# Mamba and experts on one core: token mix and norm two batches ahead, softplus through one PSUM bank, one link of a chain per step

**Trace summary.** One profiled execution on the slowest core, in us unless ns is written; L12 is line 12 of the kernel. 1 busy time (PEld: TensorE's weight loads), 2 busy tenths in 40 slices (PEclk: granted clock), 3 DMA queues, 4 the chain that ended last, 5 costly groups with the idle time before them and its releaser, 6 DMA issues. The chain is left out here.

```text
span 2651.3 us, 17362 instructions
## 1 busy us (share of the span) xinstructions
PE 2239.5 (84%) x5348; PEld 973.1 (37%) x5348; DVE 1656.4 (62%) x2007; ACT 789.7 (30%) x1162; POOL 1249.3 (47%) x544
## 2 busy tenths in 40 slices
PE   6763879878987987986997796979899999889999
PEld 2320424423333342442433332434344444334443
DVE  2476477676767757767777787663339999832000
ACT  2442343343344334334324433321330000301211
POOL 0579558766856865865776788730000000600000
PEclk8877879989988998997999998989999999999999
DMA  4323212222322322332233233200100000566321
GB/s 169 112 85 113 98 61 91 96 87 81 104 83 72 97 98 65 91 108 72 77 106 85 78 93 102 87 24 1 40 0 0 0 0 0 214 247 241 119 79 56
DMA packets 104304, 227.48 MB, mean 86 GB/s; under 512 B 14416, under 2 KB 25480, under 8 KB 97312
## 3 DMA queue, kind: packets, MB, share of 16 engines
q1 hardware_dynamic: 99376, 200.30, 23.4%
q10 hardware_dynamic: 2304, 16.78, 1.5%
q0 software_dynamic: 2544, 9.44, 0.9%
HBM read 201.83 MB, written 24.64 MB: 85 GB/s over the span
## 5 line engine op out<-in xcount | busy, mean ns | idle before, releaser
L327 POOL TENSOR_TENSOR h<-h,c_row 128x1024 f32<-128x1024 f32 x256 | 603.0, 2356 | 440.3 <-DVE h L770 440.0
L321 POOL TENSOR_TENSOR h<-du,b_row 128x1024 f32<-128x1024 f32 x256 | 611.1, 2387 | 80.2 <-DVE du L763 57.1
L770 DVE TENSOR_TENSOR_SCAN h<-ps,h 128x512 f32<-128x512 f32 x512 | 607.7, 1209 | 37.5 <-POOL h L321 35.3
L476 PE MATMUL ps<-h,ident 128*128 128x512 f32 x768 | 425.9, 685 | 194.3 <-POOL h L327 156.0
L353 ACT ACTIVATE ps<-delta,a_neg 128x512 f32<-128x512 f32 x512 | 352.0, 690 | 595.0 <-DVE h L770 594.2
L476 PEld LDWEIGHTS ps<-h,ident 128*128 128x128 f32 x768 | 153.1, 210 | 417.2 <-POOL h L327 254.2
L476 PE MATMUL ps<-m_act,down_w 128*128 128x512 f32 x512 | 251.1, 614 | 14.7 <-DVE m_act L802 14.7
L476 PE MATMUL ps<-mx,up_w 128*128 128x512 f32 x512 | 243.5, 598 | 16.1 <-DVE m_act L795 16.1
L1488 POOL MEMSET base_f<- 128x128 f32 x1 | 0.2, 206 | 520.0 <-POOLq L1025 520.0
L795 DVE SCALAR_TENSOR_TENSOR m_act<-m_act,ps 128x512 f32<-128x512 f32 x160 | 108.4, 678 | 217.7 <-ACT m_act L439 217.6
L439 ACT ACTIVATE m_act<-ps 128x512 f32<-128x512 f32 x160 | 95.5, 597 | 306.5 <-PE ps L476 306.5
(11 more groups left out here) (195 smaller groups left out, 2701.3 us busy)
## 6 DMA issues: line engine op xcount, KB each, us to landing
b_row<-bc_dram SPq DMA_DIRECT2D x256, 256.0 KB, 3.1
c_row<-bc_dram SPq DMA_DIRECT2D x256, 256.0 KB, 3.1
tw<-in_tw_dram SPq DMA_DIRECT2D x16, 1024.0 KB, 12.9
own_w<-mixed ACTq DMA_DIRECT2D x16, 1024.0 KB, 8.5
tw<-own_w SPq DMA_DIRECT2D x16, 1024.0 KB, 7.9
x_in<-in_x_dram SPq DMA_DIRECT2D x15, 1024.0 KB, 5.9
out_dram<-x_in POOLq DMA_DIRECT2D x8, 512.0 KB, 7.5
part_w<-base_part POOLq DMA_DIRECT2D x6, 512.0 KB, 5.3
```

The source lines that it names most:

```text
L321: nc.gpsimd.tensor_tensor(h[:, k % TILES], du[:, 2 * half:2 * half + 2, :], spread_over(b_row[:, k % 2, :], 2), ALU.mult)\
L327: nc.gpsimd.tensor_tensor(h[:, k % TILES], h[:, k % TILES], spread_over(c_row[:, k % 2, :], 2), ALU.mult)\
L476: return nc.tensor.matmul(o, w, x, start=first, stop=last)
L770: V.tensor_tensor_scan(v, ps[:, 2 + i, :], v, 0.0, ALU.mult, ALU.add).then_inc(scan_vector.sem, 1)
```

**Old kernel.**

- time, median of 3 (lowest to highest): 2662.09 us (2658.05 to 2664.52)
- profiled execution: its own time, its span: 2653.09 us, 2651.3 us
- TensorE matmul busy: 2239.5 us (84%), 5348 instructions
- VectorE busy: 1656.4 us (62%), 2007 instructions
- ScalarE busy: 789.7 us (30%), 1162 instructions
- GpSimd busy: 1249.3 us (47%), 544 instructions
- GpSimd idle ahead of `h<-h,c_row` (line 327): 440.3 us, nearly all released by the scan (line 770)
- mean granted TensorE clock: 0.922 of full speed

**Task.**

```python
h = einsum('bhid,oi,od->bho', x, weighted_sum, weight)        # token mix
# Mamba on layernorm(h), d_inner 512, 16 states
x_in, z = split(h @ W_in)
u = silu(conv4(x_in) + conv_b)
dt, Bm, Cm = split(u @ W_xproj)
delta = softplus(dt @ W_dt + b_dt)                            # = max(v, 0) + ln(1 + exp(-|v|))
state = exp(delta * A) * state + (delta * u) * Bm             # scan over the tokens
y = (sum(state * Cm) + D_skip * u) * silu(z)
h = h + y @ W_out
# experts on layernorm(h): 4 shared blocks and 16 experts, 4 of them chosen by token
h = h + sum(combine * (silu(up) @ down)) + silu(h @ shared_up) @ shared_down
```

**Modification.** The token mix and the norm of the Mamba input leave `prep` and become `norm(n, k)` at steps 9 to 15, run for batch r + 2 instead of r + 1; the first two batches are done ahead of the loop, the second between the steps of `prep(0, k)`. `prep` now begins with the projections at k = 0, takes banks 4, 6 and 7 in turn, and its links mostly stand one step apart. The step-size matmul has the bias as one more row of its weights; it is computed once for `|v|` and once again for `max(v, 0)`, all through bank 4. Routing uses bank 5 alone and its links move by one or two steps; two pairs of expert steps stand at k = 20 and 25 (before: 14 and 23). On TensorE the sums stand first in a step, as before, and prep and norm now stand ahead of routing and experts. VectorE's second `du` moves from step 3 to step 8. The diff is cut to its core: removed bodies stand in the listing above, and routing links that only changed their k are left out.

```diff
...
-    PREP_END = 15
-    TURN_AT = 16
...
-    moe_at = [14 + (9 * j) // 10 for j in range(MOE)] + [KSTEP, KSTEP + 1]
+    PREP_END = 16
+    TURN_AT = 17
+    X_BANKS, Z_BANKS = (4, 6, 7, 4), (6, 7, 6, 7)
+    moe_at = [14 + j - (j >= 7) - (j >= 13) for j in range(MOE)] + [KSTEP, KSTEP + 1]
...
+                (taps[:], a["taps"]), (tap_b[:], a["tap_b"]), (xd[XD:XD + 1, :], a["ones"]), (d_skip[:], a["d_skip"]),
...
-                (w_dt[2 * NS:XD, :], a["w_dt"]),
+                (w_dt[2 * NS:XD + 1, :], a["w_dt"]),
...
             load_x(1, 0)
+            load_x(1, 1)
+            load_x(2, 0)
...
-                    if k == 4 and r + 1 < B:
-                        load_x(r + 1, 1)
-                    if k == 8 and r + 2 < B:
-                        load_x(r + 2, 0)
-                    if k == 8 and r + 2 == B:
...
+                    if k == 11 and r + 2 < B:
+                        load_x(r + 2, 1)
+                    if k == 16 and r + 3 < B:
+                        load_x(r + 3, 0)
+                    if k == 16 and r + 3 == B:
+                        sp.wait_ge(norm_tensor.sem, norm_tensor.at(B - 1, "tok"))
                         for dst, name in ((qkv_w, "qkv_w"), (o_w, "o_w")):
                             sp.dma_start(dst, a[name].rearrange("(c p) o -> p c o", p=P)).then_inc(proj_loaded, 16)
-                    if k == 17 and r + 1 < B:
+                    if k == 14 and r + 1 < B:
                         store_rows(r + 1)
...
+                        act.wait_ge(prep_vector.sem, prep_vector.at(r, f"delta{2 * half + 1}"))
...
+            def norm(n, k):
+                if k == 12:
+                    act.wait_ge(norm_tensor.sem, norm_tensor.at(n, "tok"))
+                    A.activation(hT[:, :, tok_cols(n)], ps[:, 6:8, :], ACT.Copy).then_inc(norm_scalar.sem, 1)
+                if k == 13:
+                    act.wait_ge(norm_vector.sem, norm_vector.at(n, "xc"))
+                    A.activation(m_act[:], xc[:], ACT.Square).then_inc(norm_scalar.sem, 1)
+                if k == 14:
+                    act.wait_ge(norm_tensor.sem, norm_tensor.at(n, "var"))
+                    A.activation(inv[:, 0, :], ps[:, 7, 0:4], ACT.Sqrt, bias=eps[:, 0:1]).then_inc(norm_scalar.sem, 1)
...
+                    A.activation(zg[:, q, c, :], ps[:, Z_BANKS[c], :], ACT.Tanh, scale=0.5).then_inc(prep_scalar.sem, 1)
+                def magnitude(c):
+                    after_tensor(f"dt{c}")
+                    A.activation(delta[:, q, c, :], ps[:, 4, :], ACT.Abs).then_inc(prep_scalar.sem, 1)
+                if k == 0:
                     first_tap(0)
+                if k == 1:
                     first_tap(1)
                     u_gate(0)
+                if k == 2:
+                    first_tap(2)
+                    u_gate(1)
+                if k == 3:
+                    first_tap(3)
+                    u_gate(2)
+                if k == 4:
+                    z_gate(0)
+                    u_gate(3)
+                if k == 5:
+                    z_gate(1)
+                if k == 6:
+                    after_tensor("xd")
+                    A.activation(xd[0:XD, :], ps[0:XD, 4, :], ACT.Copy).then_inc(prep_scalar.sem, 1)
+                    z_gate(2)
+                if k == 7:
+                    z_gate(3)
+                    magnitude(0)
                 if k == 8:
...
+                    magnitude(1)
+                    magnitude(2)
                 if k == 9:
...
+                    magnitude(3)
+                    for pair in range(2):
+                        v = delta[:, q, 2 * pair:2 * pair + 2, :]
                         act.wait_ge(prep_scalar.sem, prep_scalar.at(n, f"abs{2 * pair + 1}"))
                         A.activation(v, v, ACT.Exp, scale=-1.0).then_inc(prep_scalar.sem, 1)
...
+                if k == 10:
+                    for pair in range(2):
+                        v = delta[:, q, 2 * pair:2 * pair + 2, :]
                         act.wait_ge(prep_scalar.sem, prep_scalar.at(n, f"exp{pair}"))
                         A.activation(v, v, ACT.Ln, bias=1.0).then_inc(prep_scalar.sem, 1)
...
+                if j == 0 and m + 3 < B:
+                    act.wait_ge(norm_tensor.sem, norm_tensor.at(m + 3, "var"))
...
             act.wait_ge(setup_vector.sem, setup_vector.at(0, "pad"))
...
+            for k in range(PREP_END):
                 prep(0, k)
+                norm(1, k)
             decay(0, 0)
...
+                    if r + 2 < B:
+                        norm(r + 2, k)
...
+            def norm(n, k):
+                half = XC // 2
                 def tokens(hi, first, end):
                     for c in range(first, end):
                                       hi == 0 and c == 0, hi == 1 and c == half - 1)
                     return last
+                if k == 9:
+                    if n:
+                        pe.wait_ge(prep_vector.sem, prep_vector.at(n - 1, "zg3"))
+                    pe.wait_ge(x_loaded[0], n * 16 + 16)
+                    tokens(0, 0, half).then_inc(norm_tensor.sem, 1)
+                if k == 11:
+                    pe.wait_ge(x_loaded[1], n * 16 + 16)
+                    tokens(1, 0, half // 2)
+                if k == 12:
+                    tokens(1, half // 2, half).then_inc(norm_tensor.sem, 1)
+                if k == 13:
+                    pe.wait_ge(norm_scalar.sem, norm_scalar.at(n, "h"))
+                    for c in range(HC):
+                        last = mm(ps[:, 6, :], means[:], hT[:, c, tok_cols(n)], c == 0, c == HC - 1)
+                    last.then_inc(norm_tensor.sem, 1)
+                if k == 14:
+                    pe.wait_ge(norm_scalar.sem, norm_scalar.at(n, "sq"))
+                    token_sums(ps[:, 7, :], m_act).then_inc(norm_tensor.sem, 1)
+                if k == 15:
+                    pe.wait_ge(norm_vector.sem, norm_vector.at(n, "inv"))
+                    spread_tokens(6, inv[:, 0, :]).then_inc(norm_tensor.sem, 1)
+            def prep(n, k):
+                q = n % 2
+                def after_scalar(name):
+                    pe.wait_ge(prep_scalar.sem, prep_scalar.at(n, name))
+                def after_vector(name):
+                    pe.wait_ge(prep_vector.sem, prep_vector.at(n, name))
                 def project_in(bank, o):
                     for c in range(HC):
                         last = mm(ps[:, bank, :], w_in[:, c, o * P:(o + 1) * P], xc[:, c, :], c == 0, c == HC - 1)
                     last.then_inc(prep_tensor.sem, 1)
                 def step(c):
-                    mm(ps[:, 4 + c, :], w_dt[2 * NS:XD, c * P:(c + 1) * P], xd[2 * NS:XD, :], True, True).then_inc(prep_tensor.sem, 1)
+                    mm(ps[:, 4, :], w_dt[2 * NS:XD + 1, c * P:(c + 1) * P], xd[2 * NS:XD + 1, :], True, True).then_inc(prep_tensor.sem, 1)
                 if k == 0:
+                    pe.wait_ge(norm_vector.sem, norm_vector.at(n, "xn"))
+                    if n >= 3:
+                        pe.wait_ge(expert_vector.sem, expert_vector.at(n - 3, f"a{MOE - 1}"))
+                    elif n:
+                        pe.wait_ge(prep_vector.sem, prep_vector.at(n - 1, "delta3"))
+                    project_in(4, 0)
+                if k == 1:
                     if n >= 3:
                         pe.wait_ge(expert_vector.sem, expert_vector.at(n - 3, "res"))
...
-                        pe.wait_ge(prep_vector.sem, prep_vector.at(n - 1, "delta0"))
...
+                    project_in(6, 1)
+                    project_in(7, 2)
                 if k == 3:
...
+                    after_vector("u0")
+                    project_in(4, 3)
                 if k == 4:
...
+                    after_vector("u1")
+                    project_in(6, DC)
                 if k == 5:
...
+                    after_vector("u2")
+                    project_in(7, DC + 1)
                 if k == 6:
...
                     after_vector("u3")
                     for c in range(DC):
...
+                        last = mm(ps[0:XD, 4, :], w_x[:, c, :], u[:, q, c, :], c == 0, c == DC - 1)
                     last.then_inc(prep_tensor.sem, 1)
...
+                    after_vector("zg0")
+                    project_in(6, DC + 2)
+                if k == 7:
+                    after_vector("zg1")
+                    project_in(7, DC + 3)
                     after_scalar("xd")
+                    step(0)
+                if k == 8:
+                    after_scalar("abs0")
+                    step(1)
+                    after_scalar("abs1")
                     step(2)
+                if k == 9:
+                    after_scalar("abs2")
                     step(3)
...
+                if k == 11:
+                    after_scalar("abs3")
                     step(0)
...
+                    after_vector("delta0")
                     step(1)
+                if k == 12:
+                    after_vector("delta1")
+                    step(2)
```

(107 more changed lines are left out.)

152 lines of the change are left out of this document (22 added, 130 removed).

**Effect.** New time over old: 1.0059, so slower.

The changed kernel takes 2681.23 us (median of 7, 2673.51 to 2685.18) against 2664.52 us of the kernel before beside it: a ratio of 1.0059 with a 95% interval of 1.004 to 1.0077, slower by about 17 us. The profiled execution took 2673.64 us, its span is 2671.6 us, 20.3 us longer than before.

A forecast was written before the change was run, and what follows sets the result against it. TensorE's 185 us plus about 2.4 was taken as the pace, leaving at most 31 us a round. Rounds 1 to 5 (80) plus round 6 (30) minus the start (25) gave 85 us off 2662: 2577 us, between 2500 and 2660.

The forecast's parts named there:

- No engine is full: In a full loop round of 218.5 us, GpSimd works 150 us and TensorE 185, losing 68 and 33 us.
- waits that the change was expected to remove: In the first 14 steps of a round: routing mean about 11.7 us, input-norm mean about 6; z gates 39.6 in all.
- The start pays: Ahead of the loop, batch 1's mix (9.5 + 7.0 us), its load and a queue before the B-row store cost about 25 us.
- The named way to the other side: One-bank step sizes and mix stall VectorE like the old means, expert waits stay, start's 25 us remain: about 2687 us; slower 0.15.
- 16 us a round, and 30 in round 6: Gain in the Mamba loop: 16 us for each of rounds 1 to 5 (80 us), about 30 for mix-free round 6.
- TensorE's idle time over the whole round (31 us): TensorE sets the pace of a full round, 185 us plus about 2.4, leaving at most 31 us to win.
- new crossings: In steps 9 to 12 the mix, about 17 us, falls beside the one-bank step sizes and eats part of the gain.
- four products were counted as 2.4 us: Four more step-size matmuls on TensorE each round, estimated at about 2.4 us from 0.6 us each in the token mix.

**Why the prediction was wrong.**

The forecast was 2577 us, 85 us faster: 16 us won in each of five full rounds, 30 in the round without a mix, 25 lost at the start. The kernel became 17 us slower (ratio 1.0059).

**The main cause.** Ahead of the loop, the mix and norm of batch 1 make the first state 32 us later, and the eight rounds together win back only 12 us, because what a round gains in steps 3 to 9 (20.4 us) it loses again in steps 1 and 2 (9.2 us) and 10 to 13 (13.0 us; all three in round 4). The first two losses were shown by undoing them: with batch 1's mix put into round 0 the kernel took 2656.55 us; with one residual add put back ahead of the convolution, 2645.1 us. The third was undone in part: with the load of `x` moved so that it no longer blocked the rows of `B`, 2669.82 us; without the repeated step-size matmuls (so with less work and another `delta`), 2647.36 us; with both, 2622.45 us. With the mix in round 0, the add ahead and the load in another queue at once, and no work left out, the kernel took 2612.05 us, 1.8% under the kernel before.

**What was right.**

- No engine is full over a round. TensorE works 190.9 of 218.3 us after the change and GpSimd 150.8; removing waits without removing work shortened round 4 from 218.3 to 211.6 us where the add, the load and batch 1's mix were all moved. TensorE's work over the round did not set its length. Inside the round it comes close: TensorE is busy 33.5 of 36.8 us in steps 3 to 9 and 38.7 of 42.8 in steps 10 to 13.
- Most of the waits that the change was expected to remove went: VectorE's wait for the routing mean fell from 84 us to 2, that for the input mean from 64.9 to 39.3 (28.6 of it ahead of the loop), and steps 3 to 9 from 57.1 to 36.8 us. The waits of the z gates stayed (39.6 and 39.8 us).
- The start pays. The term was 25 us and measured 31.8. Batch 1's mix alone stretches on TensorE from 74.8 to 103.7 us with the step sizes of batch 0 in between, and its norm runs on to 114.9 us; the estimate counted the mix, its load and the row store, not the norm's links.
- The named way to the other side, 2687 us if the one-bank step sizes and the mix stall VectorE as the old means did, came close to what happened (2681), and its mechanism was part of it: the new `delta` wait is 110.6 us, the removed routing and input mean waits are 108. That the times agree so well is in part luck: it took 25 us for the start and nothing won, and the runs show 32 us and 12 won.

**The step that failed: 16 us a round, and 30 in round 6.** Measured were 5.0 us less in round 1, 0.2 to 0.5 less in rounds 2, 4 and 5, 4.1 more in round 3, and 6.2 less in round 6. The sum bounded the gain by TensorE's idle time over the whole round (31 us) and took half of it, so it left 15 us for new crossings, the places where moved work now meets other work. In round 4, steps 3 to 9 and 14 to 31 won 22.4 us and the crossings cost 22.2.

What the bound left out is where the work goes. The mix, with the repeated step-size matmuls, brings TensorE's busy time in steps 10 to 13 from 21.4 to 38.7 us, more than the 29.9 us that these steps took before. Round 6 of the same run has the repeated matmuls but no mix and no load of `x`, and there steps 10 to 13 took 30.9 us, 1.0 more than before:

```profile
1457.55:1488.45 30.90, 21.31 (x32) 6.83 (x31) 22.63 (x43) 13.05 (x17) 18.67 (x9) 0.72 0.20 67
```

So nearly all of the 13.0 us hangs on the mix and its load, as TensorE's work or as stalls behind them. Round 6, for which 30 us were forecast, won 14.0 us in steps 3 to 9 and 2.8 in 14 to 31 and lost 9.6 in steps 1 and 2. Three new crossings could have been read from the order of the programs:

1. *A wait put ahead of an urgent operation.* Prep now begins at step 0, so on VectorE its first convolution stands at step 1, ahead of the residual add at step 2. The convolution's input comes from a projection that TensorE runs behind the output projection, so it waits 6.4 us, and the add that frees the banks for the new round's sums waits with it although its data have been there since 959.4 us. The add moved ahead of prep took steps 1 and 2 of a round from 23.9 to 16.0 us and the whole kernel down by about 34 us. The Trainium skill says in "TensorE: Matmul & The Clock Gate", in the section on the array's 16 sub-arrays, that VectorE's and ScalarE's instruction queues are strictly first in, first out; the trace agrees, the add ran at 965.34 us, right behind the convolution and the scan.
2. *A chain through one bank behind a long block.* The repeated matmul for `max(v, 0)` waits its turn on TensorE behind the first half of the mix (7.13 us) and the sums of two steps, and each of the four waits for VectorE to empty the bank. VectorE stood 110.6 us at it. Without the repeat, so without the wait and the work, the kernel gained about 32 us. The work was also mis-sized: four products were counted as 2.4 us, but each stands as two matmul records of about 0.56 us in the trace where the clock was high, 4.5 us a round; the 0.6 us taken from the token mix is also the time of one record.
3. *A load queue that waits for the mix.* The rows of `B` and the second half of `x` share SyncE's program. The load at step 11 waits for the first half of the mix, which now runs at step 9 of the same round, and the rows come 12 us late, in six rounds. Read alone, GpSimd's 71.8 us of waiting make this the largest loss. But issuing that load from ScalarE gave only about 12 us: the same wait came back as one for the scan, which the second point held up to nearly the same moment. Where the repeat was gone, moving the load gave 25 us more (2647.36 to 2622.45). The Trainium skill, in "DMA: Bandwidth & Descriptors", section "Issuing engines are not separate DMA queues", says that transfers started by different engines run on the same 16 DMA engines, so that a further issuer saves only the time it takes to start them; the trace agrees for the load of `x`, whose second halves took a median of 5.2 us to land when ScalarE issued them, the median of all its loads when SyncE did. What vanished was the rows' place behind a waiting issuer, and their landing right behind `x` (6.4 us against 3.2).

**Still open.** Without the repeat and with the load moved, steps 10 to 13 still take 33.5 us against 29.9 before, with TensorE busy 30.4 of them, and VectorE's wait for the input mean is 80.8 us in all there, against 39.3 in the changed kernel: the mix itself and its same-step norm links, which no run took out of these steps. How much of the 13.0 us is the mix's work and how much each stall is therefore not shown. The scan's wait for the decay, 38.4 us (1.4 before), was undone by no run either (36.1 us with repeat and load gone). Round 3 of the changed kernel, 222.5 us and 4 us over its neighbours, met a lower clock; its rows stand in the last section.

**What to carry to other kernels.**

When links of a chain are moved to other steps of a software pipeline, follow each engine's new program order around the new place: ask which urgent operation (here a residual add, a row load, a scan) now stands behind one that waits, and price that, not only the waits that go. Two waits that end at nearly the same time hide each other, so a wait's total does not tell what removing it gives: 71.8 us of waiting for rows were worth about 12 us alone. An engine's idle time over a round is no room in the steps to which work is moved: here 38.7 us of TensorE's time came to stand where 29.9 us had passed before. Work that is done one batch earlier must be done once ahead of the loop, where nothing covers it, unless a light first round can take it.

**What the runs showed of the hardware.**

The same 16 matmul records, the first half of the token mix, took 7.13 us in the changed kernel and 10.00 us in the run without the repeated matmuls. The granted clock was 1.00 over the first, and 0.55 over the first 6.4 us of the second, near the lower of TensorE's two levels (1.2 of 2.4 GHz), then 1.00 again:

```profile
1017.20:1024.30 7.10, 7.10 (x18) 3.27 (x18) 2.34 (x2) 6.96 (x8) 1.53 (x1) 1.00 0.00 0
```

```profile
998.10:1004.50 6.40, 6.40 (x9) 2.70 (x10) 2.63 (x3) 6.34 (x8) 0.98 (x1) 0.55 0.01 3
1004.50:1008.00 3.50, 3.50 (x10) 1.59 (x9) 2.21 (x8) 3.21 (x4) 0.00 (x0) 1.00 0.00 0
```

In the eight microseconds ahead of them TensorE was busy 7.31 of 8.00 us at a granted clock of 0.72 in the run without the repeat, and 6.51 of 7.20 us at 0.76 in the changed kernel. So a mean granted clock over a round, 0.92 in both, says little about the clock that a given block of matmuls meets.

The same shows from round to round of the changed kernel. Steps 3 to 9 of round 3 hold as many matmul records (100) as those of round 4 and took 4.6 us longer, and TensorE was busy 4.6 us longer:

```profile
757.41:798.77 41.36, 38.12 (x100) 15.95 (x99) 30.90 (x41) 18.57 (x29) 33.53 (x14) 0.83 0.23 70
```

In round 4 they took 36.77 us, with TensorE busy for 33.53, at a granted clock of 0.95. That covers the 4 us by which round 3 is longer than its neighbours. In the last 13.77 us of the stretch, from 785.00 us, the granted clock was 0.63, nearer the lower level, and in the 15.00 us ahead of that 0.89 with TensorE busy for 14.19. Why it fell in this round and not in the next is not shown.
